# Final combine of a mixture-of-experts layer: high and low parts added by TensorE in one set of 128 columns instead of side by side, and the output written per tile

## The chip, the cores and the metric

The kernel runs on the 8 cores of one Trainium2 chip, each core on its own two sequences, with no traffic between cores. The metric is the device time of the slowest core in microseconds (us). Engines are named as the profile names them: PE is TensorE's matmul, PEld its weight load, DVE VectorE, ACT ScalarE, POOL GpSimd, SP SyncE.

## The reference

For 16 sequences of 256 tokens with 128 channels the reference computes one attention layer with a post-layernorm and one mixture-of-experts layer with a post-layernorm. Only the second half matters here:

```python
expert_inputs = jax.vmap(lambda h, i: h[i])(hidden_states, token_indices)   # top 32 tokens of each of 16 experts
gate = jax.nn.silu(jnp.einsum('becd,edf->becf', expert_inputs, w1))
value = jnp.einsum('becd,edf->becf', expert_inputs, w2)
expert_out = jnp.einsum('becf,efd->becd', gate * value, w3)
weighted = expert_out * expert_weights[..., None]
output = zeros(s, d).at[idx.reshape(-1)].add(weighted)                      # the combine
x = _layernorm(x + output, axis=-1)                                         # the last norm
```

## The kernel before

Each core holds two sequences (b = 0, 1), each in two tiles of 128 tokens (t = 0, 1). The 16 experts with 32 slots each make 512 slots, worked in four quads (q = 0 to 3) of 128 slots. Every engine has its own list of calls, written out by hand; the order in that list is the order on the engine, and semaphores tie the lists together. There is no planner.

For each quad, PE runs `gate_value`, `transpose_hidden` and `expert_down` (line 1005). ACT then writes the weighted result of the quad as its high part in the type float32r (`weighted`, line 440), and DVE writes what is missing to full float32 as a low part, float32r too (`weighted_low`, line 681). Both lie side by side in `yehl[b][:, q, 0:2, :]`, 2 x 128 columns.

`combine(b, q)` (lines 1009 to 1025) puts the slots of a quad back to their tokens. The stationary operand is `place`, a 0/1 matrix of 128 slots x 128 tokens; the moving operand is all 256 columns of `yehl`. So high and low parts go to 256 columns of a PSUM bank of their own (`sum_bank`, line 77), and they accumulate over the four quads. The first term of each sum is x2 itself, also split in high and low, through an identity matrix (line 1020). DVE's `combined` (line 687) then adds the two halves with a `tensor_reduce` into `y3`. The last norm works on `y3`: `sums` (line 578), `moments` (line 582), `variance_eps` (line 586), POOL's `inv_std` (line 265) and `normalise` (line 591) into `outs`. SP sends one DMA for each sequence once both of its tiles are done (line 219).

Near the end PE's list reads: `combine(1, 0)`, `transpose_hidden(1, 3)`, `expert_down(1, 2)`, `combine(0, 0)` to `combine(0, 3)`, `expert_down(1, 3)`, `combine(1, 1)`, `combine(1, 2)`, `keep_warm(1, 0, 2)` (two bf16 matmuls whose result is not used, line 842), `combine(1, 3)`.

Of the kernel before, what the change touches and what calls it, by code (L numbers as in the profile page):

```python
# [17 lines left out]
ALU = mybir.AluOpType  # L18
ACT = mybir.ActivationFunctionType
AX = mybir.AxisListType  # L20
# [7 lines left out]
P = 128  # L28
# [7 lines left out]
def post_ln_layer(nc, shapes, d):  # L36

    B, S, D, M, DH, FF, E, EF, HID = (shapes[n] for n in ("B", "S", "D", "M", "DH", "FF", "E", "EF", "HID"))
    H = D // DH
    T = S // P  # L40
# [6 lines left out]
    Q = E // EQ  # L47
# [6 lines left out]
    with ExitStack() as ctx:  # L54
        def sb(name, shape, dt=F32):
            return ctx.enter_context(nc.sbuf_tensor(name, shape, dt))

        def sem(name):
            return ctx.enter_context(nc.semaphore(name))

        def per_seq(make, name, *args):
            return [make(f"{name}{b}", *args) for b in range(B)]

        bank = ctx.enter_context(nc.psum_tensor("bank", [P, 4 * B, 512], F32))
# [9 lines left out]
        def sum_bank(b, t):  # L74


            return bank[:, (2 + t, t)[b], 0:2 * D]


        ident = sb("ident", [P, P])  # L80
        ident_r = sb("ident_r", [P, P], F32R)
# [38 lines left out]
        y = per_seq(sb, "y", [P, T, D])  # L120
        zhat = per_seq(sb, "zhat", [P, T, D])
        zT = per_seq(sb, "zT", [P, T, P])
        reluT = per_seq(sb, "reluT", [P, T, FC, P])
        y2 = per_seq(sb, "y2", [P, T, D])
        x2 = per_seq(sb, "x2", [P, T, D])
        x2hl = per_seq(sb, "x2hl", [P, T, 2, D], F32R)
        x2T = per_seq(sb, "x2T", [P, T, P])

        stats = [per_seq(sb, f"stats{n}_", [P, T, 6]) for n in range(3)]
        mv = [per_seq(sb, f"mv{n}_", [P, T, 2]) for n in range(3)]  # L130
        ve = [per_seq(sb, f"ve{n}_", [P, T]) for n in range(3)]
        rstd = [per_seq(sb, f"rstd{n}_", [P, T]) for n in range(3)]
# [22 lines left out]
        place = per_seq(sb, "place", [P, Q, S], F32R)  # L155
# [3 lines left out]
        hm = per_seq(sb, "hm", [P, Q, EF])  # L159
        hT = per_seq(sb, "hT", [P, Q, EC, P])  # L160
        yehl = per_seq(sb, "yehl", [P, Q, 2, D], F32R)
        y3 = per_seq(sb, "y3", [P, T, D])
        outs = per_seq(sb, "outs", [P, T, D])


# [14 lines left out]
        s_st = [[sem(f"s_st{b}_{t}") for t in range(T)] for b in range(B)]  # L180
        s_mv = [[sem(f"s_mv{b}_{t}") for t in range(T)] for b in range(B)]
        s_rstd = [[sem(f"s_rstd{b}_{t}") for t in range(T)] for b in range(B)]
        s_zhat = per_seq(sem, "s_zhat"); s_zt_pe = per_seq(sem, "s_zt_pe"); s_zT = per_seq(sem, "s_zT")
        s_up = per_seq(sem, "s_up"); s_relu = per_seq(sem, "s_relu"); s_down = per_seq(sem, "s_down")
        s_y2 = per_seq(sem, "s_y2"); s_x2 = per_seq(sem, "s_x2"); s_x2h = per_seq(sem, "s_x2h"); s_x2l = per_seq(sem, "s_x2l")
# [7 lines left out]
        s_g = per_seq(sem, "s_g"); s_xg = per_seq(sem, "s_xg")  # L193
        s_gv = per_seq(sem, "s_gv"); s_th = per_seq(sem, "s_th"); s_sg = per_seq(sem, "s_sg"); s_hm = per_seq(sem, "s_hm")
        s_ht_pe = per_seq(sem, "s_ht_pe"); s_hT = per_seq(sem, "s_hT")
        s_yp = per_seq(sem, "s_yp"); s_ye = per_seq(sem, "s_ye"); s_yl = per_seq(sem, "s_yl"); s_c = per_seq(sem, "s_c")
        s_y3 = per_seq(sem, "s_y3"); s_fin = per_seq(sem, "s_fin"); s_out = sem("s_out")

        block = ctx.enter_context(nc.Block())

# [1 line left out]
        @block.sync  # L202
        def _(sp):
            sp.dma_start(w_qk[:], d["w_qk"]).then_inc(s_ld_qk, 16)
            sp.dma_start(w_vo[:], d["w_vo"]).then_inc(s_ld_vo, 16)
            sp.dma_start(x_tok[0][:], d["x"][0].rearrange("(t p) d -> p t d", p=P)).then_inc(s_ld_x, 16)
            sp.dma_start(x_tok[1][:], d["x"][1].rearrange("(t p) d -> p t d", p=P)).then_inc(s_ld_x, 16)
            sp.dma_start(wf1[:], d["W1"]).then_inc(s_ld_f1, 16)
            sp.dma_start(cols[:], d["cols"]).then_inc(s_ld_f1, 16)
            sp.dma_start(wf2[:], d["wf2"]).then_inc(s_ld_f2, 16)  # L210
            sp.dma_start(b2r[:], d["b2"].to_broadcast([P, D])).then_inc(s_ld_f2, 16)
            sp.dma_start(rw[:], d["rw"]).then_inc(s_ld_r, 16)
            for q in range(Q):
                quad = slice(q * EQ, (q + 1) * EQ)
                sp.dma_start(wgv[:, quad], d["wgv"][:, quad]).then_inc(s_ld_gv[q], 16)
                sp.dma_start(wdn[:, quad], d["wdn"][:, quad]).then_inc(s_ld_dn[q], 16)
            for b in range(B):
                sp.wait_ge(s_fin[b], T)
                sp.dma_start(d["out"][b].rearrange("(t p) d -> p t d", p=P), outs[b][:]).then_inc(s_out, 16)
            sp.wait_ge(s_out, 16 * B)  # L220


        @block.gpsimd
# [296 lines left out]
        def _(dve):  # L520
# [49 lines left out]
                dve.scalar_tensor_tensor(dst[b][:, t, :], attended(b, t)[:, h, 0:D], rden[b][:, t, h:h + 1],  # L570
                                         src[b][:, t, :], ALU.mult, ALU.add).then_inc(s_done[b], 1)

            norm_of = ((y, s_y, zhat, s_zhat), (y2, s_y2, x2, s_x2), (y3, s_y3, outs, s_fin))

            def sums(n, b, t):
                src, s_src, _, _ = norm_of[n]
                dve.wait_ge(s_src[b], t + 1)
                dve.bn_stats(stats[n][b][:, t, :], src[b][:, t, :]).then_inc(s_st[b][t], 1)

            def moments(n, b, t):  # L580
                dve.wait_ge(s_st[b][t], n + 1)
                dve.bn_aggr(mv[n][b][:, t, :], stats[n][b][:, t, :]).then_inc(s_mv[b][t], 1)  # L582

            def variance_eps(b, t):
                dve.wait_ge(s_mv[b][t], 3)
                dve.tensor_scalar(ve[2][b][:, t:t + 1], mv[2][b][:, t, 1:2], LN_EPS, None, ALU.add).then_inc(s_mv[b][t], 1)  # L586

            def normalise(n, b, t):
                src, _, dst, s_done = norm_of[n]
                dve.wait_ge(s_rstd[b][t], min(2 * n + 2, 5))  # L590
                dve.tensor_scalar(dst[b][:, t, :], src[b][:, t, :], mv[n][b][:, t, 0:1], rstd[n][b][:, t:t + 1],
                                  ALU.subtract, ALU.mult).then_inc(s_done[b], 1)

            def ffn_out(b, t):
# [83 lines left out]
            def weighted_low(b, q):  # L678

                dve.wait_ge(s_ye[b], q + 1)  # L680
                dve.scalar_tensor_tensor(yehl[b][:, q, 1, :], ps(b, 3)[:, 0:D], slot[b][:, 1, q:q + 1],  # L681
                                         yehl[b][:, q, 0, :].bitcast(F32), ALU.mult, ALU.subtract).then_inc(s_yl[b], 1)

            def combined(b, t):

                dve.wait_ge(s_c[b], t + 1)
                dve.tensor_reduce(y3[b][:, t, :], sum_bank(b, t).rearrange("p (n d) -> p d n", n=2), AX.X, ALU.add).then_inc(s_y3[b], 1)

            constants()

# [10 lines left out]
            mask_scores(0, 1)  # L701
            head_sum(0, 0, 1)
            sums(0, 0, 0)
            moments(0, 0, 0)
            denominators(0, 1)
            reciprocals(0, 1)
            head_sum(0, 1, 0)
            normalise(0, 0, 0)
            head_sum(0, 1, 1)
            mask_scores(1, 0)  # L710
            sums(0, 0, 1)
            moments(0, 0, 1)
            mask_scores(1, 1)
            normalise(0, 0, 1)
            denominators(1, 0)
            reciprocals(1, 0)
            head_sum(1, 0, 0)
            head_sum(1, 0, 1)
            sums(0, 1, 0)
            denominators(1, 1)  # L720
            moments(0, 1, 0)
            reciprocals(1, 1)
            head_sum(1, 1, 0)
            head_sum(1, 1, 1)
            normalise(0, 1, 0)
            sums(0, 1, 1)
            moments(0, 1, 1)
# [79 lines left out]
            weighted_low(1, 1)  # L807
            weighted_low(0, 3)
            weighted_low(1, 2)
            combined(0, 0)  # L810
            sums(2, 0, 0)
            combined(0, 1)
            weighted_low(1, 3)
            sums(2, 0, 1)
            moments(2, 0, 0)
            moments(2, 0, 1)
            variance_eps(0, 0)
            combined(1, 0)
            variance_eps(0, 1)
            sums(2, 1, 0)  # L820
            combined(1, 1)
            moments(2, 1, 0)
            sums(2, 1, 1)
            variance_eps(1, 0)
# [9 lines left out]
        def _(pe):  # L834
# [174 lines left out]
            def combine(b, q):  # L1009

                pe.wait_ge(s_place[b], q + 1)
                pe.wait_ge(s_yl[b], q + 1)
                if q == 0:
                    if b == 0:
                        pe.wait_ge(s_ident, 2)
                        pe.wait_ge(s_yl[0], Q)
                    else:
                        pe.wait_ge(s_hm[0], Q)
                    for t in range(T):
                        pe.matmul(sum_bank(b, t), ident_r[:], x2hl[b][:, t].rearrange("p n d -> p (n d)"), start=True, stop=False)  # L1020
                for t in range(T):
                    op = pe.matmul(sum_bank(b, t), place[b][:, q, t * P:(t + 1) * P], yehl[b][:, q].rearrange("p n d -> p (n d)"),  # L1022
                                   start=False, stop=(q == Q - 1))
                    if q == Q - 1:
                        op.then_inc(s_c[b], 1)

            keep_warm(1, 3, 9)

# [107 lines left out]
def build(nc, shapes, arrays):  # L1136

    d = {n: nc.dram_tensor(f"in_{n}", a.shape, F32, kind="ExternalInput").ap() for n, a in arrays.items()}
    d["out"] = nc.dram_tensor("out", arrays["x"].shape, F32, kind="ExternalOutput").ap()
    post_ln_layer(nc, shapes, d)  # L1140
# [45 lines left out]
```

## Time and profile before

| what | value |
|---|---|
| median of 3 runs | 67.0 us (66.48 to 67.35) |
| the profiled execution, its own time | 67.31 us |
| its span on the slowest core (core 7) | 64.9 us, first to last instruction |
| spans of the other cores | 63.9 to 64.7 us |
| granted TensorE clock, mean of each core | 0.974 to 0.998 |
| PE busy on core 7 | 57.9 us (89%) |
| PEld busy | 37.2 us (57%) |
| DVE busy | 42.6 us (66%) |

The profiled execution lies 0.31 us above the median, and its own time 2.4 us above the span. All rows further down are from core 7. A clock of 1.00 is TensorE's full 2.4 GHz. A matmul in plain float32 leaves two records in the trace for each one that the program writes, a float32r matmul and a transpose leave one; both types are printed as f32 in the PE rows. Each PE record has a PEld record beside it.

### The profile page before, as it was taken

To read this page: it belongs to the slowest core of one execution; us is meant where nothing else is said; L and a number is where in the kernel's file an instruction comes from. 1 tells how busy PE (TensorE), PEld (TensorE's weight loads), DVE (VectorE), ACT (ScalarE), POOL (GpSimd) and SP (SyncE) were. 2 spreads that over 40 slices of the span, in tenths; PEclk is the share of its full clock that TensorE was granted. 3 is DMA by queue.
4 is the path that set the end of the run, shared out by engine and by line. 5 is a ranking of instruction groups with operands and counts; after the bars stand their busy time and mean duration, and the time that the engine had idled before them with its cause. 6 is when DMAs were issued, how large, how long until landed. Compare 5 with 4: busy or idle time off the path is not lost.

```text
span 64.6 us, 1404 instructions; the slowest of 8 cores (63.9 to 64.9 us)
## 1 busy us (share of the span) xinstructions
PE 57.6 (89%) x473; PEld 36.8 (57%) x473; DVE 42.6 (66%) x156; ACT 33.3 (52%) x113; POOL 25.9 (40%) x71
## 2 busy tenths in 40 slices
PE   4999999999999999999999999899999999997000
PEld 1327488898979997994523452343734248773000
DVE  0032245279679998249999998999826477269940
ACT  0902049969354495890563549274989458411000
POOL 6950001600413246716786399730398000003730
PEclk9999999999999999999999999999999999999998
DMA  0789799999999999992000000000000000000022
GB/s 0 152 264 166 189 378 355 221 195 284 353 337 231 287 342 411 365 216 112 0 5 0 0 10 0 0 0 0 0 0 10 0 0 0 0 0 0 0 81 81
DMA packets 3542, 8.15 MB, mean 126 GB/s; under 512 B 464, under 2 KB 2256, under 8 KB 3024
## 3 DMA queue, kind: packets, MB, share of 16 engines
q1 hardware_dynamic: 3248, 7.81, 41.1%
q10 hardware_dynamic: 288, 0.26, 1.3%
q8 instruction: 3, 0.05, 0.3%
q14 instruction: 3, 0.02, 0.2%
HBM read 7.81 MB, written 0.26 MB: 125 GB/s over the span
## 4 chain that ended last, share of the span: by engine, by line
PE 59%; DVE 21%; ACT 11%; issue 2%; POOL 2%; POOLq 1%; ACTq 0%
PE bank L842 8%; PE bank L984 6%; PE bank L872 6%; PE bank L1005 5%; PE bank L924 5%; PE bank L909 4%; PE bank L900 4%; ACT slot L419 3%; PE bank L934 3%; PE bank L993 3%; PE bank L1022 3%; DVE left L622 3%; DVE idx L627 3%; PE bank L882 3%; PE bank L891 3%
## 5 line engine op out<-in xcount | busy, mean ns | idle before, releaser
L842 PE MATMUL bank<-const-bfloat16-1.0 128*128 128x512 bf16 x39 | 12.7, 439 | 0.8 <-PEq L1181 0.8
L265 POOL TENSOR_TENSOR rstd<-ve,minus_half 128x1 f32<-128x1 f32 x12 | 6.6, 564 | 10.5 <-DVE ve L586 9.8
L294 POOL TENSOR_SCALAR place<-iota,slot 128x256 fp32r<-128x256 f32 x8 | 7.3, 919 | 4.4 <-ACT slot L419 4.4
L984 PE MATMUL bank<-wgv,xg 128*32 128x512 f32 x64 | 8.1, 600 | 0.0
L842 PEld LDWEIGHTS bank<-const-bfloat16-1.0 128*128 128x128 bf16 x39 | 3.7, 110 | 5.4 <-issue 4.2
L381 ACT ACTIVATE reluT<-bank,cols 128x128 f32<-128x128 f32 x16 | 4.8, 369 | 3.2 <-PE bank L924 3.2
L671 DVE SCALAR_TENSOR_TENSOR sg<-th,bank 128x256 f32<-128x256 f32 x8 | 3.3, 413 | 3.1 <-ACT th L429 3.1
L1005 PE MATMUL bank<-wdn,hT 128*32 128x128 f32 x128 | 4.9, 276 | 0.0
L359 ACT ACTIVATE feat<-bank,negmax 128x128 f32<-128x128 f32 x16 | 4.6, 378 | 0.6 <-DVE negmax L537 0.6
L934 PE MATMUL bank<-wf,reluT 128*128 128x128 f32 x32 | 4.6, 275 | 0.0
L429 ACT ACTIVATE th<-bank 128x256 f32<-128x256 f32 x8 | 3.1, 385 | 2.6 <-PE bank L984 2.4
L924 PE MATMUL bank<-zT,wf 128*128 128x128 f32 x32 | 4.4, 275 | 0.0
L1005 PEld LDWEIGHTS bank<-wdn,hT 128*32 128x32 f32 x128 | 3.3, 109 | 2.0 <-issue 1.3
L872 PE MATMUL bank<-wfeat,xT 128*128 128x256 f32 x16 | 4.2, 384 | 0.1
L261 POOL TENSOR_TENSOR ve<-mv,inner_eps 128x1 f32<-128x1 f32 x4 | 0.8, 190 | 8.9 <-DVE mv L582 8.9
L440 ACT ACTIVATE yehl<-bank,slot 128x128 fp32r<-128x128 f32 x8 | 2.9, 368 | 2.4 <-PE bank L1005 2.3
L253 POOL TENSOR_TENSOR resid<-x_tok,b2r 128x256 f32<-128x256 f32 x2 | 1.4, 728 | 6.9 <-DMA b2r<-in_b 6.9
L537 DVE TENSOR_REDUCE negmax<-bank 128x4 f32<-128x512 f32 x4 | 2.8, 689 | 2.1 <-PE bank L872 2.1
L934 PEld LDWEIGHTS bank<-wf,reluT 128*128 128x128 f32 x32 | 4.1, 194 | 0.0
L924 PEld LDWEIGHTS bank<-zT,wf 128*128 128x128 f32 x32 | 4.0, 194 | 0.0
L681 DVE SCALAR_TENSOR_TENSOR yehl<-bank,slot,yehl 128x128 fp32r<-128x128 f32 x8 | 2.8, 349 | 1.9 <-ACT yehl L440 1.6
L433 ACT ACTIVATE hT<-bank 128x256 f32<-128x256 f32 x8 | 3.1, 383 | 1.9 <-PE bank L993 1.9
(106 smaller groups left out, 124.1 us busy)
## 6 DMA issues: line engine op xcount, KB each, us to landing
wgv<-in_wgv SPq DMA_DIRECT2D x4, 1024.0 KB, 16.0
wdn<-in_wdn SPq DMA_DIRECT2D x4, 512.0 KB, 17.4
xT<-in_xT ACTq DMA_DIRECT2D x2, 128.0 KB, 4.2
x_tok<-in_x SPq DMA_DIRECT2D x2, 128.0 KB, 4.9
wf<-in_W SPq DMA_DIRECT2D x1, 256.0 KB, 5.5
wf<-in_wf SPq DMA_DIRECT2D x1, 256.0 KB, 5.3
out<-outs SPq DMA_DIRECT2D x2, 128.0 KB, 1.9
w_qk<-in_w_qk SPq DMA_DIRECT2D x1, 192.0 KB, 3.7
```

Source lines behind the costliest of these rows:

```text
L265: pool.tensor_tensor(rstd[n][b][:, t:t + 1], ve[n][b][:, t:t + 1], minus_half[:, t:t + 1], ALU.pow).then_inc(s_rstd[b][t], 1)
L294: pool.tensor_scalar(place[b][:, q, :], iota[:], slot[b][:, 0, q:q + 1], None, ALU.is_equal).then_inc(s_place[b], 1)
L359: op = act.activation(feat[b][:, t, f, :], ps(b, 2 * t)[:, f * M:(f + 1) * M], ACT.Exp, bias=negmax[b][:, t, f:f + 1])
L381: op = act.activation(reluT[b][:, t, c, :], ps(b, 2 * t + 1 - pair)[:, n * P:(n + 1) * P], ACT.Relu, bias=cols[:, 2 + c:3 + c])
L429: act.activation(th[b][:, q, :], ps(b, q % 2)[:, 0:EF], ACT.Tanh, scale=0.5).then_inc(s_th[b], 1)
L671: dve.scalar_tensor_tensor(sg[b][:, q, :], th[b][:, q, :], 1.0, ps(b, q % 2)[:, 0:EF], ALU.add, ALU.mult).then_inc(s_sg[b], 1)
L842: pe.matmul(ps(b, n), warm[:, 0:P], warm, start=True, stop=True)
L872: op = pe.matmul(ps(b, 2 * t)[:, n * H * M:(n + 1) * H * M], xT[b][:, t * P:(t + 1) * P], wfeat[:, some].rearrange("p f m -> p (f m)"), st ...
L924: op = pe.matmul(ps(b, 2 * t + 1 - pair)[:, n * P:(n + 1) * P], wf1[:, c * P:(c + 1) * P], zT[b][:, t], start=True, stop=True)
L934: op = pe.matmul(ps(b, 2 * t + 1)[:, 0:D], reluT[b][:, t, c, :], wf2[:, c, :], start=(c == 0), stop=(c == FC - 1))
L984: op = pe.matmul(ps(b, q % 2)[j * CAP:(j + 1) * CAP, :], xg[b][:, e * CAP:(e + 1) * CAP], wgv[:, e].rearrange("p n f -> p (n f)"), start=T ...
L1005: op = pe.matmul(ps(b, 3)[j * CAP:(j + 1) * CAP, 0:D], hT[b][:, q, c, j * CAP:(j + 1) * CAP], wdn[:, q * EQ + j, c, :], start=(c == 0), st ...
```

## The change

The sums of high and low part use the same 128 columns: for every sum there are now two matmuls of 128 moving columns, part 0 and part 1, where there was one of 256, with the same stationary operand issued for each. `combined` and `y3` are gone; `sums` and `normalise` of the last norm read the PSUM bank itself. The semaphore on the end of a sum is one for each tile. SP sends one DMA for each tile: four of 64 KB in place of two of 128 KB.

```diff
-            return bank[:, (2 + t, t)[b], 0:2 * D]
+            return bank[:, (2 + t, t)[b], 0:D]
...
-                sp.wait_ge(s_fin[b], T)
-                sp.dma_start(d["out"][b].rearrange("(t p) d -> p t d", p=P), outs[b][:]).then_inc(s_out, 16)
-            sp.wait_ge(s_out, 16 * B)
+                for t in range(T):
+                    sp.wait_ge(s_fin[b], t + 1)
+                    sp.dma_start(d["out"][b, t * P:(t + 1) * P], outs[b][:, t, :]).then_inc(s_out, 16)
+            sp.wait_ge(s_out, 16 * B * T)
...
-                dve.wait_ge(s_src[b], t + 1)
-                dve.bn_stats(stats[n][b][:, t, :], src[b][:, t, :]).then_inc(s_st[b][t], 1)
+                if n == 2:
+                    dve.wait_ge(s_c[b][t], 1)
+                else:
+                    dve.wait_ge(s_src[b], t + 1)
+                dve.bn_stats(stats[n][b][:, t, :], sum_bank(b, t) if n == 2 else src[b][:, t, :]).then_inc(s_st[b][t], 1)
...
-                dve.tensor_scalar(dst[b][:, t, :], src[b][:, t, :], mv[n][b][:, t, 0:1], rstd[n][b][:, t:t + 1],
+                dve.tensor_scalar(dst[b][:, t, :], sum_bank(b, t) if n == 2 else src[b][:, t, :], mv[n][b][:, t, 0:1], rstd[n][b][:, t:t + 1],
...
-            def combined(b, t):
-
-                dve.wait_ge(s_c[b], t + 1)
-                dve.tensor_reduce(y3[b][:, t, :], sum_bank(b, t).rearrange("p (n d) -> p d n", n=2), AX.X, ALU.add).then_inc(s_y3[b], 1)
...
-                        pe.matmul(sum_bank(b, t), ident_r[:], x2hl[b][:, t].rearrange("p n d -> p (n d)"), start=True, stop=False)
+                        for part in range(2):
+                            pe.matmul(sum_bank(b, t), ident_r[:], x2hl[b][:, t, part], start=(part == 0), stop=False)
                 for t in range(T):
-                    op = pe.matmul(sum_bank(b, t), place[b][:, q, t * P:(t + 1) * P], yehl[b][:, q].rearrange("p n d -> p (n d)"),
-                                   start=False, stop=(q == Q - 1))
+                    for part in range(2):
+                        op = pe.matmul(sum_bank(b, t), place[b][:, q, t * P:(t + 1) * P], yehl[b][:, q, part],
+                                       start=False, stop=(q == Q - 1 and part == 1))
                     if q == Q - 1:
-                        op.then_inc(s_c[b], 1)
+                        op.then_inc(s_c[b][t], 1)
```

On PE, the last stretch before, from `expert_down` of quads (1, 1) and (0, 3) to the end (`yehl`/`place` are the sums over quads, `x2hl`/`ident_r` their first terms, `hm` the transposes, `const` the matmuls without a use):

```order
L1005 MATMUL bank<-wdn,hT 32x128 x16
L1020 MATMUL bank<-x2hl,ident_r 128x256 x2
L1022 MATMUL bank<-yehl,place 128x256 x2
L993 MATMUL bank<-ident,hm 128x128 x2
L1005 MATMUL bank<-wdn,hT 32x128 x8
L1020 MATMUL bank<-x2hl,ident_r 128x256 x2
L1022 MATMUL bank<-yehl,place 128x256 x8
L1005 MATMUL bank<-wdn,hT 32x128 x8
L1022 MATMUL bank<-yehl,place 128x256 x4
L842 MATMUL bank<-const-bfloat16-1.0 128x512 x2
L1022 MATMUL bank<-yehl,place 128x256 x2
```

And the same stretch of PE in the changed kernel:

```order
L999 MATMUL bank<-wdn,hT 32x128 x16
L1015 MATMUL bank<-x2hl,ident_r 128x128 x4
L1018 MATMUL bank<-yehl,place 128x128 x4
L987 MATMUL bank<-ident,hm 128x128 x2
L999 MATMUL bank<-wdn,hT 32x128 x8
L1015 MATMUL bank<-x2hl,ident_r 128x128 x4
L1018 MATMUL bank<-yehl,place 128x128 x16
L999 MATMUL bank<-wdn,hT 32x128 x8
L1018 MATMUL bank<-yehl,place 128x128 x8
L836 MATMUL bank<-const-bfloat16-1.0 128x512 x2
L1018 MATMUL bank<-yehl,place 128x128 x4
```

Nothing changes places; 20 matmuls of 256 columns have become 40 of 128.

On DVE, the last stretch before, from the last `weighted_low` calls (`yehl`) to the end of the program:

```order
L681 SCALAR_TENSOR_TENSOR yehl<-bank,slot,yehl 128x128
L578 BN_STATS stats_0<-y 128x6
L582 BN_AGGR mv_0<-stats_0 128x2 x2
L586 TENSOR_SCALAR ve_0<-mv_0 128x1
L687 TENSOR_REDUCE y<-bank 128x128
L586 TENSOR_SCALAR ve_0<-mv_0 128x1
L578 BN_STATS stats_1<-y 128x6
L687 TENSOR_REDUCE y<-bank 128x128
L582 BN_AGGR mv_1<-stats_1 128x2
L578 BN_STATS stats_1<-y 128x6
L586 TENSOR_SCALAR ve_1<-mv_1 128x1
```

And in the changed kernel:

```order
L684 SCALAR_TENSOR_TENSOR yehl<-bank,slot,yehl 128x128
L581 BN_STATS stats_0<-bank 128x6
L585 BN_AGGR mv_0<-stats_0 128x2 x2
L589 TENSOR_SCALAR ve_0<-mv_0 128x1 x2
L581 BN_STATS stats_1<-bank 128x6
L585 BN_AGGR mv_1<-stats_1 128x2
L581 BN_STATS stats_1<-bank 128x6
L589 TENSOR_SCALAR ve_1<-mv_1 128x1
```

The reduces are gone (two more stood ahead of this stretch), the rest keeps its order, and the statistics read `bank`, which is PSUM.

## Rows read from the trace of the kernel before

**Rows 1.** Span and clock of the cores: first to last instruction, mean granted TensorE clock.

```profile
core 0: 64.7 us, clock 0.996
core 7: 64.9 us, clock 0.974
```

**Rows 2.** Chain of waits, core 7: start us, us, what, number of records.

```profile
53.78 1.01 PE bank L1005 x32
54.79 0.43 PE bank L1020 x2
55.22 0.24 PE bank L1022 x2
55.46 0.22 PE bank L993 x2
55.68 0.57 PE bank L1005 x16
56.25 0.43 PE bank L1020 x2
56.68 0.95 PE bank L1022 x8
57.63 0.57 PE bank L1005 x16
58.21 0.67 PE bank L1022 x4
58.88 0.45 PE bank L842 x2
59.33 0.22 PE bank L1022
...
59.57 0.42 DVE y L687
...
60.32 0.32 DVE y L687
...
61.11 0.67 POOL rstd L265
```

**Rows 3.** Timeline, core 7: start us, us, engine, line, operation, count, idle before.

```profile
58.68 0.35 DVE L681 SCALAR_TENSOR_TENSOR yehl<-bank,slot,yehl 128x128 fp32r<-128x128 f32 x1
...
59.14 0.30 PEld L1022 LDWEIGHTS bank<-yehl,place 128*128 128x128 f32 x2 [0.31 <-issue]
...
59.58 1.10 POOL L265 TENSOR_TENSOR rstd<-ve,minus_half 128x1 f32<-128x1 f32 x2 [9.39 <-DVE ve L586]
...
61.11 1.08 POOL L265 TENSOR_TENSOR rstd<-ve,minus_half 128x1 f32<-128x1 f32 x2 [0.43 <-DVE ve L586]
```

**Rows 4.** Timeline, core 7, SP's queue: output DMAs, and two of the loads.

```profile
61.77 1.23 SPq L219 DMA_DIRECT2D out<-outs  x2
...
0.79 0.39 SPq L204 DMA_DIRECT2D w_qk<-in_w_qk  x1
1.24 0.42 SPq L205 DMA_DIRECT2D w_vo<-in_w_vo  x1
```

**Rows 5.** Timeline, weight loads (PEld) alone: float32r sums, then a float32 stretch.

```profile
56.41 1.02 PEld L1022 LDWEIGHTS bank<-yehl,place 128*128 128x128 f32 x8
...
58.14 0.53 PEld L1022 LDWEIGHTS bank<-yehl,place 128*128 128x128 f32 x4 [0.20 <-issue]
...
22.21 0.97 PEld L924 LDWEIGHTS bank<-zT,wf 128*128 128x128 f32 x8
```

**Rows 6.** Groups by line and shape: busy us, mean ns of one, idle before.

```profile
L1022 PEld LDWEIGHTS bank<-yehl,place 128*128 128x128 f32 x16 | 2.2, 189 | 0.5 <-issue 0.5
L1005 PEld LDWEIGHTS bank<-wdn,hT 128*32 128x32 f32 x128 | 3.3, 109 | 2.0 <-issue 1.3 <-ACT hT L433 0.4
L842 PEld LDWEIGHTS bank<-const-bfloat16-1.0 128*128 128x128 bf16 x39 | 3.7, 110 | 5.4 <-issue 4.2
```

**Rows 7.** Timeline, matmuls (PE) alone: float32 with 256 moving columns.

```profile
9.06 1.03 PE L872 MATMUL bank<-wfeat,xT 128*128 128x256 f32 x4
```

**Rows 8.** One line's instructions, ns min/median/max, of lines 1022, 872 and 578.

```profile
L1022 PE MATMUL bank<-yehl,place x16: 278/282/386, 55.1 to 59.4; 128*128 128x256 f32 x16
...
L872 PE MATMUL bank<-wfeat,xT x16: 379/379/763, 6.1 to 13.7; 128*128 128x256 f32 x16
...
L578 DVE BATCH_NORM_STATS2 stats<-y x12: 279/294/295, 16.5 to 60.7; 128x6 f32<-128x128 f32 x12
```

**Rows 9.** Groups by line and shape, DVE: one operation from SBUF and from PSUM.

```profile
L616 DVE MAX8 val<-left 16x8 f32<-16x256 f32 x6 | 2.4, 399 | 0.0
...
L616 DVE MAX8 val<-bank 16x8 f32<-16x256 f32 x2 | 0.8, 415 | 0.0
```

**Rows 10.** Stretches, core 7: length, busy time by engine, clock, DMA share, GB/s.

```profile
56.00:57.60 1.60, 1.60 (x26) 1.29 (x16) 0.39 (x2) 0.46 (x2) 0.00 (x0) 1.00 0.00 0
57.60:59.60 2.00, 2.00 (x25) 1.29 (x24) 1.85 (x9) 0.37 (x1) 0.02 (x1) 1.00 0.04 8
...
62.70:63.35 0.65, 0.00 (x0) 0.00 (x0) 0.00 (x0) 0.00 (x0) 0.00 (x0) 0.50 0.67 192
63.35:64.10 0.75, 0.00 (x0) 0.00 (x0) 0.00 (x0) 0.00 (x0) 0.00 (x0) 0.50 0.61 175
```

**Rows 11.** Output DMAs of line 219, from issue to landing.

```profile
DMA to landing us min/median/max: 1.9/1.9/1.9
```

More of the change, by code:

```diff
@@ L161, in post_ln_layer @@
         yehl = per_seq(sb, "yehl", [P, Q, 2, D], F32R)
-        y3 = per_seq(sb, "y3", [P, T, D])
         outs = per_seq(sb, "outs", [P, T, D])
@@ L195, in post_ln_layer @@
         s_ht_pe = per_seq(sem, "s_ht_pe"); s_hT = per_seq(sem, "s_hT")
-        s_yp = per_seq(sem, "s_yp"); s_ye = per_seq(sem, "s_ye"); s_yl = per_seq(sem, "s_yl"); s_c = per_seq(sem, "s_c")
-        s_y3 = per_seq(sem, "s_y3"); s_fin = per_seq(sem, "s_fin"); s_out = sem("s_out")
+        s_yp = per_seq(sem, "s_yp"); s_ye = per_seq(sem, "s_ye"); s_yl = per_seq(sem, "s_yl"); s_c = [[sem(f"s_c{b}_{t}") for t in range(T)] for b in range(B)]
+        s_fin = per_seq(sem, "s_fin"); s_out = sem("s_out")
         block = ctx.enter_context(nc.Block())
@@ L571, in head_sum @@
                                          src[b][:, t, :], ALU.mult, ALU.add).then_inc(s_done[b], 1)
-            norm_of = ((y, s_y, zhat, s_zhat), (y2, s_y2, x2, s_x2), (y3, s_y3, outs, s_fin))
+            norm_of = ((y, s_y, zhat, s_zhat), (y2, s_y2, x2, s_x2), (None, None, outs, s_fin))
             def sums(n, b, t):
                 src, s_src, _, _ = norm_of[n]
-                dve.wait_ge(s_src[b], t + 1)
-                dve.bn_stats(stats[n][b][:, t, :], src[b][:, t, :]).then_inc(s_st[b][t], 1)
+                if n == 2:
[3 more added lines that the diff above has]
+                dve.bn_stats(stats[n][b][:, t, :], sum_bank(b, t) if n == 2 else src[b][:, t, :]).then_inc(s_st[b][t], 1)
             def moments(n, b, t):
@@ L809, in _ @@
             weighted_low(1, 2)
-            combined(0, 0)
             sums(2, 0, 0)
-            combined(0, 1)
             weighted_low(1, 3)
@@ L817, in _ @@
             variance_eps(0, 0)
-            combined(1, 0)
             variance_eps(0, 1)
             sums(2, 1, 0)
-            combined(1, 1)
             moments(2, 1, 0)
```

## The prediction

> **What bounds the kernel now.** I read the cores first: all eight lie within 1 us at nearly full clock [rows 1], so core 7 speaks for the kernel. Then the chain of waits from 54 us on, where the change acts [rows 2]. From 53.78 to 59.55 us it is PE alone, one piece against the next with no other engine between them: the quads' down matmuls, the transposes, and all 20 float32r matmuls of the combine. PE is the bound there, at full clock [rows 10]. After 59.55 the chain changes: DVE reduces (0.42 us), statistics, a second reduce (0.32 us), then POOL's powers from 61.11, the last `normalise`, a DMA. So a microsecond added to PE ahead of 59.5 is paid whole, and one taken from DVE after 59.55 is won whole.
>
> One wait stands beside PE: the last `weighted_low` runs 58.68 to 59.03, and PE's weight load for the last sums starts at 59.14, while the second unused bf16 matmul ends its streaming only near 59.27 [rows 2, 3]. PE and that wait are level within about 0.1 us, so PE work added between 58.2 and 59.2 is not hidden by it.
>
> **PE: 20 more matmuls.** 20 matmuls of 256 columns become 40 of 128, with 40 weight loads in place of 20. No row shows a float32r matmul with 128 moving columns. What one costs in a stream is the larger of two paces, streaming and weight loading.
>
> Streaming: a record of a float32r matmul with 256 columns lasts 282 ns; a float32 one with 256 columns lasts 379 ns and they follow at (1.03 - 0.379)/3 = 0.217 us, which is 512 steps at 2.4 GHz, two for each column and record [rows 7, 8]. The float32r stream of x8 follows at (1.02 - 0.189)/7 = 0.119 us, near the 0.107 that 256 steps take, one for each column [rows 5, 6]. Halving the columns would bring streaming to about 0.053 us if that rate holds.
>
> Weight loading: the load of `place` takes 189 ns with 128 columns, while a float32 load with 32 columns takes 109 ns [rows 6]. The 96 columns between them cost 80 ns, 0.83 ns each, so 128 columns hold the loading path for 107 ns; the rest is latency, which overlaps. In the float32 stretch, loads of the same 128 columns follow at (0.97 - 0.189)/7 = 0.112 us, and in the combine at 0.119 and (0.53 - 0.189)/3 = 0.114 [rows 5]. Nothing in the code lets the second matmul of a pair keep the weights of the first.
>
> So weight loading, which now just fits under 256 streamed columns, becomes the pace: 0.115 us for each of the 40, between 0.107 and 0.119. The lower bound for an unseen case is 0.053 (the load is somehow not the pace), the upper 0.217 (128 columns at four steps each take as long as 256 at two). I take 0.115 since the load is the same instruction on the same operand and its pace is in the rows.
>
> The sum for PE: 14 of the 20 stand ahead of the last `expert_down`, 4 between it and the bf16 pair, 2 in `combine(1, 3)`. Fourteen shift everything behind them. Waits that could absorb them do not: the last `weighted_low` is fed by that `expert_down` and moves with it. The next four delay the bf16 pair and the last sums. Of the last two, one delays tile 0; the other delays tile 1, whose statistics come 0.3 us after tile 0's in any case. 19 x 0.115 = **+2.2 us** (ends: 0 and 19 x (2 x 0.217 - 0.119) = +6.0).
>
> The Trainium skill's page TensorE: Matmul & The Clock Gate, section Back-to-back issue gap, says that a stream of weight load and matmul pairs with 128 columns sustains about 81 ns each. By it the sum for PE would be 19 x (0.162 - 0.119) = +0.8 us, an estimate; the rows' 0.112 to 0.119 for 4-byte weights speak against it, and it is a rival below.
>
> **DVE: the reduces.** Four go. Those of sequence 0 ran under PE and free nothing on the path. Those of sequence 1 are in the chain with 0.42 and 0.32 us [rows 2]: **-0.74 us**. POOL must have done sequence 0's powers: now 59.58 to 60.68, that is until 2.0 us after the last `weighted_low` starts, and the pair for sequence 1 starts 0.43 us later [rows 3]. With PE later by five matmuls against that `weighted_low`, tile 0 of sequence 1 ends 1.4 us after it starts, its power is due 0.8 us later, at 2.2: POOL is just free, so the gain stays whole. Where PE loses little, POOL is next, and the gain shrinks to 0.43 us.
>
> `bn_stats` (294 ns now, from SBUF [rows 8]) and `normalise` now read PSUM. The same operation from PSUM and from SBUF differs by 415 - 399 = 16 ns [rows 9]; three such stand on the path: **+0.05 us**, between 0 and 0.1.
>
> **SP: four issues, four small transfers.** An issue takes 0.39 us, the next starts 0.45 after it [rows 4]; the size of the transfer makes no difference there. The four tiles are normalised within about 1.1 us of each other: with the first done at 0, the others at about 0.3, 0.6 and 1.1. SP's issues then start at 0, 0.45, 0.9 and 1.4, so the last waits some 0.3 us on the queue: **+0.3 us** (0 to 0.4). Its transfer is half as long: the 128 KB now keep the DMA engines busy in a stretch of 0.65 to 0.75 us out of 1.9 to landing [rows 10, 11], so half saves about **-0.3 us** (0 to -0.35). The first three transfers are done before the last and cost nothing.
>
> The Trainium skill's page DMA: Bandwidth & Descriptors, section Anatomy of one DMA, puts a fixed cost of about 2 us on each DMA, whatever its size, most of it the write's receipt. The 1.9 us here agree in size. By that rule the half transfer saves 0.15 us, an estimate, and the sum would be 0.15 us higher.
>
> **Sum.** 2.2 - 0.74 + 0.05 + 0.3 - 0.3 = +1.5 us on the profiled execution's 67.31 us, so 68.8. The median of the runs is 67.0, 0.3 lower, and the forecast for a median is 67.0 + 1.5 = **68.5 us**. The likeliest case's own range is 67.8 to 69.2.
>
> **The rivals.**
>
> *Streaming at float32's rate.* A float32r matmul of 128 columns takes four steps for each column, and a pair 0.43 us where 256 columns took 0.119. For it: the weight load of float32r is priced like float32's, so the type alone doesn't give the single-step rate, and only 256-column matmuls are seen at that rate in the whole trace (lines 968, 1020, 1022). Against it: it remains one record. Time: +6.0 - 0.74 + 0.05 = +5.3, so **72.3 us**. Chance 0.26.
>
> *Not slower: the second load is cheap.* If PE does not pay 0.107 us for each load (the bf16 load of the same shape takes 110 ns in place of 189 [rows 6], so the loading path can be faster), a pair costs 0.107 to 0.162 and PE gains or loses next to nothing: -0.2 to +0.8 us. POOL then holds the tail, with -0.43 in place of -0.74. Sum: -0.6 to +0.3, **66.4 to 67.3 us**. It decides from 0.09 us for each matmul downward: there 19 more cost under 1.2 us and the total stays within 0.8 us of now. The skill's 81 ns lies here. Chance 0.18.
>
> *The change does less than it says.* If PE had slack ahead of 57.6 us that the chain doesn't show, a part of the fourteen would vanish: `expert_down(1, 3)` needs `weighted_low(1, 2)`, done at 57.07, and starts at 57.56, so 0.4 us of PE's work is ahead of need, not behind it; slack there would have to be a wait, and there is none. Chance 0.04, about 67.8.
>
> **How the numbers follow.** The likeliest case has 0.52. A measurement of this kernel tells about 2% (1.3 us) from no change; slower by that means over 68.3. The likeliest case is centred on 68.5 and lies above 68.3 in about six of ten; with the float32 rate that gives 0.31 + 0.26 = 0.57 slower. Within 2%: the rest of the likeliest, the cheap load, the slack, 0.40. Faster by 2% (under 65.7) would need PE to lose nothing and the transfers to gain as well: 0.03. The range takes the likeliest case and the float32 rate with what the price of 0.217 may miss: 67.3 to 72.7; left out is the cheap load, most of it, under 0.2.
>
> **What would show it.** PE records of lines 1015 and 1018 of about 222 to 282 ns that follow at 0.11 to 0.12 us show the forecast; records of 380 ns at 0.21 the float32 rate; a pace under 0.09 the cheap load. The last sums' end should move from 59.6 to about 61.8 us. On DVE no reduce, statistics of 0.29 to 0.32 us directly behind PE, POOL's second pair 0.8 us after the first tile's sum in place of 1.56. On SP four issues 0.45 apart, the last some 0.3 us after its `normalise`. The forecast is wrong if PE's loads overlap in another way than in the stretches before, or if reading PSUM costs DVE over 0.1 us each.

## The result and the profile after

| | before | after |
|---|---|---|
| median of 5 runs | 66.72 us (66.48 to 67.35) | 67.65 us (67.53 to 69.15) |
| ratio to before | 1 | 1.0106, 95% interval 1.0064 to 1.0148 |

The change makes the kernel slower, by 0.9 us between the medians and by 1.1% by the ratio, which is 0.7 us (0.4 to 1.0). That is more than the noise and less than 2%; the forecast was +1.5 us, to 68.5. In the three later groups of runs the kernel before had medians of 66.99, 67.15 and 67.05 us, from 17, 31 and 23 runs, which speaks for the smaller figure.

The ratio leaves out the profiled execution of the changed kernel (69.15 us), in which one core was disturbed (core 6, a span of 67.4 us, 1.7 us late before the stretch discussed here begins), while its other seven cores span 65.1 to 65.6 us; all rows of after come from core 0 (65.3 us, clock 0.982). Cores start and drift by some tenths, so I compare lengths from fixed points, not clock times. The first point is the start of the two down matmul groups that come ahead of the first combine, the second is the start of the last `weighted_low`. In the kernel before the first lies at 53.78 and the second at 58.68 us [rows 2, 3].

The chain of waits of after: start us, length us, what ended last, records.

```profile
53.20 1.01 PE bank L999 x32
54.21 0.59 PE bank L1015 x4
54.80 0.45 PE bank L1018 x4
55.26 0.24 PE bank L987 x2
55.49 0.57 PE bank L999 x16
56.07 0.59 PE bank L1015 x4
56.66 1.78 PE bank L1018 x16
58.45 0.62 PE bank L999 x16
59.06 0.02 issue
59.09 0.38 ACT yehl L440
59.46 0.02 issue
59.49 0.35 DVE yehl L684
59.84 0.20 DVE stats L581
60.04 0.22 DVE mv L585 x2
60.26 0.07 DVE ve L589
60.33 0.07 issue
60.40 1.08 POOL rstd L265 x2
61.48 0.06 issue
61.55 0.55 POOL rstd L265
```

Two things are to be seen. Up to the last down matmuls (58.45) it is PE alone, as before, but the combine's pieces are longer: 0.59 for 0.43, 0.45 for 0.24, again 0.59 for 0.43, and 1.78 for 0.95 [rows 2]. After that the chain no longer follows PE. It goes over ACT and DVE to POOL, which works from 60.40 almost without a pause; the last combine and the bf16 pair are not in it.

The timeline of after at the same place, with the weight loads of the bf16 pair and of the last sums, the statistics that wait for these sums, and POOL: start us, us, engine, line.

```profile
59.90 0.12 PEld L836 LDWEIGHTS bank<-const-bfloat16-1.0 128*128 128x128 bf16 x2
...
60.13 0.63 PEld L1018 LDWEIGHTS bank<-yehl,place 128*128 128x128 f32 x4
60.16 0.75 PE L1018 MATMUL bank<-yehl,place 128*128 128x128 f32 x4
...
60.40 2.21 POOL L265 TENSOR_TENSOR rstd<-ve,minus_half 128x1 f32<-128x1 f32 x4 [10.77 <-DVE ve L589]
60.72 0.30 DVE L581 BATCH_NORM_STATS2 stats<-bank 128x6 f32<-128x128 f32 x1 [0.27 <-PE bank L1018]
...
61.33 0.13 DVE L589 TENSOR_SCALAR ve<-mv 128x1 f32<-128x1 f32 x1
```

Before, POOL did two powers, waited 0.43 us and did two more [rows 3]. Now all four run in 2.21 us. The third one's input is ready at 61.46, POOL is free at 61.48, and the power starts at 61.55: PE with DVE, and POOL, arrive together. In the experiments below where the input came early, all four took 2.11 to 2.12 us, so here POOL still waited 0.1 us for DVE.

Two rows are still needed from the kernel before (core 7, timeline): the load of the bf16 pair, and the last two `normalise`, which end at 62.57 us:

```profile
58.71 0.12 PEld L842 LDWEIGHTS bank<-const-bfloat16-1.0 128*128 128x128 bf16 x2
...
61.81 0.76 DVE L591 TENSOR_SCALAR outs<-y,mv,rstd 128x128 f32<-128x128 f32 x2
```

And after, core 0: the last `normalise` by the timeline, then lines 594 and 219 with their durations (ns, min/median/max) and starts, and the DMAs' landing.

```profile
62.65 0.41 DVE L594 TENSOR_SCALAR outs<-bank,mv,rstd 128x128 f32<-128x128 f32 x1
...
L594 DVE TENSOR_SCALAR outs<-bank,mv,rstd x4: 379/402/410, 61.5 to 62.6; 128x128 f32<-128x128 f32 x4
L219 SPq DMA_DIRECT2D out<-outs x4: 347/430/432, 62.0 to 63.3; - x4
...
DMA to landing us min/median/max: 1.5/1.6/1.6
```

With these rows the account is:

| stretch | before (core 7) | after (core 0) | difference |
|---|---|---|---|
| down matmuls to last `weighted_low` | 4.90 | 6.29 | +1.39 |
| `weighted_low` to the end of POOL's powers | 3.51 | 3.12 | -0.39 |
| from there to the end of the last `normalise` | 0.38 | 0.45 | +0.07 |
| from there to the start of the last output issue | 0.03 | 0.24 | +0.2 |
| issue to landing | 1.9 | 1.6 | -0.3 |
| sum | | | +1.0 |

Up to the start of the last output issue the eight cores of either trace agree with these lengths within 0.05 us; only the landing varies, from 1.8 to 2.1 us before and from 1.5 to 1.7 after. The sum lies near the +0.93 us of the medians and at the upper end of what the ratio allows. By the ratio's middle, 0.7, some 0.3 us of it are not found again in the runs, and in nine of the eleven timed versions below, too, the ratio lies 0.3 to 0.6 us under what the stretch from the down matmuls to the landing gives. Why stays open.

### The profile page after: what moved, and what is told of

It reads as the page before. It is cut to its first block, busy times and chain, and to the rows that moved or that the text cites. A ratio compares the mean times of both kernels' runs of the same rounds, so it can differ in the third digit from the quotient of the medians.

```text
span 67.4 us, 1442 instructions; the slowest of 8 cores (65.1 to 67.4 us)
## 1 busy us (share of the span) xinstructions
PE 61.2 (91%) x493; PEld 40.0 (59%) x493; DVE 41.4 (61%) x152; ACT 33.3 (49%) x113; POOL 25.8 (38%) x71
## 4 chain that ended last, share of the span: by engine, by line
PE 56%; DVE 20%; ACT 10%; DMA 6%; issue 2%; POOL 0%; ACTq 0%
PE bank L866 7%; DMA w_qk<-in_w_qk 6%; PE bank L978 6%; PE bank L1018 5%; PE bank L999 5%; PE bank L918 5%; PE bank L903 4%; PE bank L894 4%; PE bank L876 3%; ACT slot L419 3%; PE bank L928 3%; PE bank L987 3%; DVE left L625 3%; DVE idx L630 3%; PE bank L885 3%
## 5 line engine op out<-in xcount | busy, mean ns | idle before, releaser
L866 PE MATMUL bank<-wfeat,xT 128*128 128x256 f32 x16 | 5.1, 451 | 0.1
L1018 PE MATMUL bank<-yehl,place 128*128 128x128 f32 x32 | 4.4, 281 | 0.0
L1018 PEld LDWEIGHTS bank<-yehl,place 128*128 128x128 f32 x32 | 4.0, 192 | 0.3 <-issue 0.2
```

Of the source, the lines that this page charges most:

```text
L866: op = pe.matmul(ps(b, 2 * t)[:, n * H * M:(n + 1) * H * M], xT[b][:, t * P:(t + 1) * P], wfeat[:, some].rearrange("p f m -> p (f m)"), st ...
```

## The experiments

Four kernels ran in one group, four in the next, four in the last. Each group has its own runs of the kernel before, and each ratio is to those. So versions of different groups are compared by their ratios, each taken of 67 us.

**1. The pace by itself.** Seven bursts behind PE's last matmul, written to an idle bank:

```diff
+            free = bank[:, 4, :]
+            flat = yehl[1][:, 3].rearrange("p n d -> p (n d)")
+            for _ in range(16):
+                pe.matmul(free[:, 0:256], place[1][:, 3, 0:128], flat, start=True, stop=True)
+            for _ in range(16):
+                pe.matmul(free[:, 0:128], place[1][:, 3, 0:128], flat[:, 0:128], start=True, stop=True)
...
```

> The changed kernel with seven bursts of 16 float32r matmuls behind PE's last one, into a PSUM bank that nothing reads (stationary columns x moving columns): 128x256, 128x128, 128x192, 64x128, 64x256, 32x128, 32x192. Its own time means nothing; the pace inside a burst is what is read. Theory L (the weight load sets the pace at 128 moving columns, streaming costs one step of 1/2.4 ns for each moving column): 0.112 us for 128x256, 128x128 and 128x192 alike; 64x128 and 32x128 near 0.055 to 0.06; 64x256 and 32x256-like bursts 0.11; 32x192 0.08. Theory S (a float32r matmul below 256 moving columns streams at two steps for each column): 128x128 0.11, 128x192 0.16, 64x128 and 32x128 still 0.11, 32x192 0.16.

Measured: weight loads of the bursts in their order (timeline, PEld, core 0, clock 1.00). The pace is the length less one load, divided by 15.

```profile
61.25 1.98 PEld L1134 LDWEIGHTS bank<-yehl,place 128*128 128x128 f32 x16
63.15 1.88 PEld L1136 LDWEIGHTS bank<-yehl,place 128*128 128x128 f32 x16
64.94 1.87 PEld L1138 LDWEIGHTS bank<-yehl,place 128*128 128x128 f32 x16
66.73 1.06 PEld L1140 LDWEIGHTS bank<-yehl,place 128*64 128x64 f32 x16
67.72 1.80 PEld L1142 LDWEIGHTS bank<-yehl,place 128*64 128x64 f32 x16
69.50 1.06 PEld L1144 LDWEIGHTS bank<-yehl,place 128*32 128x32 f32 x16
70.52 1.41 PEld L1146 LDWEIGHTS bank<-yehl,place 128*32 128x32 f32 x16
```

| stationary x moving columns | pace, us |
|---|---|
| 128 x 256 | 0.119 |
| 128 x 128 | 0.113 |
| 128 x 192 | 0.112 |
| 64 x 128 | 0.062 |
| 64 x 256 | 0.111 |
| 32 x 128 | 0.063 |
| 32 x 192 | 0.087 |

(One load is taken as 0.19 us with 128 columns, 0.14 with 64, 0.11 with 32. The 0.14 is an estimate that lies between the other two in proportion to the columns.)

With 128 stationary columns the pace hardly moves between 128 and 256 moving columns. Halve the stationary columns, and 128 moving columns go at 0.062. So the weight load set the pace; the rival S, with 0.16 for 192 columns and 0.11 for 64 x 128, is out. Where the load is not the pace, the matmuls of 128, 192 and 256 moving columns follow at 0.063, 0.087 and 0.111: each 4 to 10 ns above what one step of 2.4 GHz for each moving column takes (0.053, 0.080, 0.107), and far from two steps. So the single-step rate holds below 256 columns too. The bursts repeat the same stationary operand, and every matmul still pays for its load. The burst of 32 x 256 that theory L mentions was not among the seven; 64 x 256 stands for it. This also settles the prediction's rival of streaming at float32's rate.

The Trainium skill, TensorE: Matmul & The Clock Gate, section LDWEIGHTS (loading the stationary operand), prices a load by its columns, P / 1.2 ns. That gives 107 ns for 128 columns, and the runs agree: 0.112 to 0.113 of pace, and about half of it, 0.062, with half the columns.

**2. Half the matmuls.** The loops over the parts run over the high part only; the low parts are left out of the sums.

```diff
-                    for part in range(2):
+                    for part in range(1):
```

> The changed kernel with the low parts of expert results and of x2 left out of the sums: 20 float32r matmuls of 128 columns in place of 40. It undoes the count and keeps the shape. If each costs 0.11 us whatever its 128 or 256 columns, PE comes back to the kernel before: the stretch from the pair of down matmuls to the last one falls from 5.25 to about 3.8 us and the time is 1.4 us under the changed kernel, at 66.2, some 0.4 under the kernel before. If the loss lay elsewhere (reading PSUM, DMAs), it stays near 67.6.

Measured: 65.96 us, ratio 0.9805 (0.9731 to 0.988). By the ratios that is 2.0 us (1.4 to 2.6) under the changed kernel and 1.3 us under the kernel before, more than the expected 1.4 and 0.4. The chain of its slowest core, core 4:

```profile
53.65 1.01 PE bank L999 x32
54.66 0.37 PE bank L1015 x2
55.03 0.23 PE bank L1018 x2
...
56.44 0.89 PE bank L1018 x8
57.34 0.62 PE bank L999 x16
```

The stretch from the down matmuls to the last one is 3.69 us, against 5.25 in the changed kernel and 3.85 before. So the fourteen more matmuls in this stretch cost 5.25 - 3.69 = 1.56 us, 0.111 each, and the old fourteen became 0.16 us cheaper in all when they went from 256 to 128 columns. All of PE's loss is their number. The rest of the gain over the changed kernel lies behind the last `weighted_low`: by the trace the powers end 0.1 us earlier, and the last output issue starts 0.03 us behind its `normalise` in place of 0.24.

**3. The reduces alone.** The kernel before, its last norm fed by half of the bank.

```diff
-                dve.bn_stats(stats[n][b][:, t, :], src[b][:, t, :]).then_inc(s_st[b][t], 1)
+                dve.bn_stats(stats[n][b][:, t, :], sum_bank(b, t)[:, 0:D] if n == 2 else src[b][:, t, :]).then_inc(s_st[b][t], 1)
...
-            combined(1, 0)
...
-            combined(1, 1)
```

> The kernel before with the four reduces left out: the last norm reads the high halves of the sums from PSUM (low halves are left out of the result, PE still computes them in 256 columns). Nothing but the DVE part of the change. Theory P (behind the last weighted_low, POOL's four powers run back to back and end 3.1 us after it starts, so the two reduces of 0.74 us on the chain give only 0.4, and normalise from PSUM takes 0.06 back): 0.3 to 0.4 us under the kernel before. Rival, as the prediction had it (the reduces are won whole): 0.7 under.

Measured: 66.63 us, ratio 0.995 (0.9915 to 0.9985), 0.34 us under its runs of before. Its slowest core, core 6, by the timeline:

```profile
58.48 0.35 DVE L684 SCALAR_TENSOR_TENSOR yehl<-bank,slot,yehl 128x128 fp32r<-128x128 f32 x1 [0.82 <-ACT yehl L440]
...
59.37 0.30 DVE L581 BATCH_NORM_STATS2 stats<-bank 128x6 f32<-128x128 f32 x1
59.39 2.11 POOL L265 TENSOR_TENSOR rstd<-ve,minus_half 128x1 f32<-128x1 f32 x4 [9.39 <-DVE ve L589]
```

POOL's four powers run without a gap and end 3.02 us behind the `weighted_low`, where they ended 3.51 before. The interval reaches from -0.1 to -0.6 us: it holds theory P's 0.3 to 0.4 and not the whole 0.7. The third power's input is ready 0.3 us before POOL is free for it. So with PE's work unchanged the reduces give 0.49 us in the rows, near the 0.43 that the prediction named for this case.

**4. The reduces, with less POOL.** Two of POOL's powers in one instruction:

```diff
+                pool.tensor_tensor(rstd[2][b][:], ve[2][b][:], minus_half[:], ALU.pow).then_inc(s_rstd[b][0], 1)
```

> As no_reduce, with POOL's two powers of sequence 0 done by one instruction on 128x2 values (0.55 us of POOL saved). Theory P: POOL is free 0.5 us earlier, the rest of the reduces' gain comes out: another 0.35 us, 0.7 under the kernel before. Rival (POOL is not the bound there): the same time as no_reduce.

Measured: 66.35 us, ratio 0.9885 (0.9843 to 0.9927), 0.77 us under before by the ratio. That is theory P's figure, but the trace does not support its working. Core 0, from the timeline and the chain of waits:

```profile
59.79 0.72 POOL L271 TENSOR_TENSOR rstd<-ve,minus_half 128x2 f32<-128x2 f32 x1 [9.59 <-DVE ve L593]
...
60.48 1.16 POOL L265 TENSOR_TENSOR rstd<-ve,minus_half 128x1 f32<-128x1 f32 x2
...
61.68 0.41 DVE outs L601
```

The merged power takes 0.72 us where one takes 0.55, and it starts later because it needs both tiles. The last `normalise` ends at 62.09, 3.41 us behind the `weighted_low` (58.68), only 0.06 us better than in experiment 3; in this chain DVE's own `normalise` follow each other. So freeing POOL hands the end to DVE. The intervals of 3 and 4 overlap, and what the rest of the difference of their ratios is stays open.

**5 and 6. The output per tile alone, and undone.** The SP part of the change put on the kernel before, and taken out of the changed one.

```diff
-                sp.wait_ge(s_fin[b], T)
-                sp.dma_start(d["out"][b].rearrange("(t p) d -> p t d", p=P), outs[b][:]).then_inc(s_out, 16)
+                for t in range(T):
+                    sp.wait_ge(s_fin[b], t + 1)
+                    sp.dma_start(d["out"][b, t * P:(t + 1) * P], outs[b][:, t, :]).then_inc(s_out, 16)
```

> The kernel before with the output sent per tile alone (four DMAs of 64 KB). From the changed kernel's trace: an issue to landing takes 1.6 us in place of 1.9, and the last issue waits up to 0.3 us for SP's queue. Theory: they cancel, within 0.1 us of the kernel before. Rival (the per-tile output is a gain of its own that hid a larger loss on PE): 0.3 us under.

> The changed kernel with the output sent per sequence again. Theory as for tile_out_only: within 0.1 us of the changed kernel, 67.5 to 67.8. Rival: 0.3 us above it.

Measured: on the kernel before 66.74 us, ratio 0.9936 (0.9893 to 0.998), 0.4 us under before (0.1 to 0.7). In the changed kernel the output per sequence has the ratio 1.0089 (1.0051 to 1.0127), no different from the 1.0106 of the changed kernel. The expected time was within 0.1 us of the kernel before, and within 0.1 us of the changed kernel. The two answers do not agree well; a gain of 0.1 to 0.3 us fits both intervals. The trace of tile_out_only (core 0) shows both terms:

```profile
L220 SPq DMA_DIRECT2D out<-outs x4: 348/434/443, 60.8 to 62.2; - x4
...
DMA to landing us min/median/max: 1.6/1.6/1.7
```

Landing is 1.6 to 1.7 us in place of 1.8 to 2.1 over the cores of the kernel before (1.9 on core 7 [rows 11]), and the last issue starts 0.24 us behind the last `normalise`, where it was 0.03. In the rows the two terms nearly cancel, as expected. The time of tile_out_only asks for a gain beyond that, the time of seq_out for none; whether there is a small one stays open.

**7 and 8. Is PE or POOL the end of the changed kernel?** The bf16 pair dropped, with POOL as it is, and with the merged power.

```diff
             combine(1, 2)
-            keep_warm(1, 0, 2)
             combine(1, 3)
```

> The changed kernel without the two bf16 matmuls ahead of the last combine: 0.45 us less PE behind the last expert_down, POOL as it is. Theory (POOL's four powers run back to back there and hold the end): the same time as the changed kernel, 67.6 to 67.8, and 0.2 to 0.4 above merged_no_pair. Rival (PE holds the end, as the prediction's sum over 19 matmuls had it): 0.4 us under the changed kernel.

> The changed kernel with POOL's two powers of sequence 0 in one instruction (0.38 us less POOL by the run before) and without the two bf16 matmuls ahead of the last combine (0.45 us less PE). Theory (behind the last weighted_low PE and POOL are level within 0.05 us, so that both have to shrink): 0.3 to 0.4 us under the changed kernel, 67.3. Rival (the tail is not where the changed kernel loses or wins): 67.6 as the changed kernel.

Measured: no_pair 67.38 us, ratio 1.0069 (1.0034 to 1.0104); merged_no_pair 67.5 us, ratio 1.0057 (1.0027 to 1.0086). By time neither is told apart from the other or from the changed kernel, and the 0.2 to 0.4 us expected between the two did not show. The traces tell more. No_pair, core 0:

```profile
59.88 0.35 DVE L684 SCALAR_TENSOR_TENSOR yehl<-bank,slot,yehl 128x128 fp32r<-128x128 f32 x1 [0.93 <-ACT yehl L440]
...
60.79 2.12 POOL L265 TENSOR_TENSOR rstd<-ve,minus_half 128x1 f32<-128x1 f32 x4 [10.79 <-DVE ve L589]
60.83 0.30 DVE L581 BATCH_NORM_STATS2 stats<-bank 128x6 f32<-128x128 f32 x1
```

The statistics of sequence 1 start 0.95 us behind the `weighted_low`, 0.28 earlier than in the changed kernel (59.49 to 60.72), but POOL ends 3.03 behind it, only 0.09 earlier. Those 0.09 us are the ones that POOL had waited in the changed kernel; then POOL holds the end, and the rest of the PE time taken away is not paid out. With the merged power the last `normalise` ends 3.41 us behind, 0.16 better than the changed kernel's 3.57. The expected 0.3 to 0.4 us is not there; as in experiment 4 the merge was worth less than I had priced it. It also brings the four tiles closer together for SP: the last output issue starts 0.24 us behind the last `normalise`, against 0.05 in no_pair.

**9 to 12. A version that beats both.** The pace and the waits say where extra matmuls cost least: behind the last `weighted_low`. So sequence 0 keeps 256 columns and its reduces, which PE's work covers. Sequence 1 is summed in 128 columns without reduces, and its combine of quad 0 moves behind the last `expert_down`.

```diff
-            return bank[:, (2 + t, t)[b], 0:D]
+            return bank[:, (2 + t, t)[b], 0:(2 * D, D)[b]]
...
             expert_down(0, 3)
-            combine(1, 0)
             transpose_hidden(1, 3)
...
             expert_down(1, 3)
+            combine(1, 0)
             combine(1, 1)
             combine(1, 2)
-            keep_warm(1, 0, 2)
             combine(1, 3)
```

> A version meant to beat both. Sequence 0 keeps 256 columns and its reduces, which PE covers; sequence 1 is summed in 128 columns, without reduces; combine(1, 0) stands behind expert_down(1, 3), so that its matmuls no longer delay the last weighted_low; no bf16 pair. By the pace of 0.11 to 0.12 us for each matmul: the last weighted_low starts 0.4 us earlier than in the kernel before (0.67 us of PE less ahead of it, 0.25 of that lost to a wait for weighted_low(1, 1)), and the last power ends 3.5 us behind it as before: 0.4 us under the kernel before, 66.5. If the extra matmuls of sequence 1 are not hidden, the same time as before.

Measured: 66.47 us, ratio 0.9927 (0.9887 to 0.9967), 0.5 us under before. On its core 0 the last `weighted_low` starts 4.56 us behind the down matmuls (53.83 to 58.39), 0.34 earlier than the 4.90 of before. The powers end 3.62 us behind it, 0.1 later than the expected 3.5.

Then the first terms of sequence 1 went back into PE's gap ahead of the last transposes, by a call `combine(1, 0, first=True)` that issues these four matmuls alone:

```diff
             expert_down(0, 3)
+            combine(1, 0, first=True)
             transpose_hidden(1, 3)
```

> As mixed_late, with the first terms of sequence 1 (four matmuls on x2, which wait for nothing late) moved back into PE's gap of 0.36 us ahead of the last transposes. PE then has 0.5 us less behind the last weighted_low; that one starts 0.1 us later. The powers end about 3.2 us behind it in place of 3.6: 0.3 us under mixed_late, 66.2. If POOL holds the end there already, the same as mixed_late.

Measured: 66.24 us, ratio 0.9875 (0.9816 to 0.9933). Its trace, core 0, has POOL nearly level with PE once more, powers ending 3.18 us behind the `weighted_low`, as expected. But that `weighted_low` starts 4.84 us behind the down matmuls, 0.28 later than in mixed_late where 0.1 was expected, and by time the two versions are not told apart.

```profile
57.98 0.35 DVE L687 SCALAR_TENSOR_TENSOR yehl<-bank,slot,yehl 128x128 fp32r<-128x128 f32 x1
58.89 2.27 POOL L266 TENSOR_TENSOR rstd<-ve,minus_half 128x1 f32<-128x1 f32 x4 [9.33 <-DVE ve L592]
```

Last, the outputs of tile 1 went to ACT's queue, on the kernel before and on mixed_first:

```diff
+            for b in range(B):
+                act.wait_ge(s_fin[b], 2)
+                act.dma_start(d["out"][b, P:2 * P], outs[b][:, 1, :]).then_inc(s_out, 16)
```

> The kernel before with the output per tile, where SP sends tile 0 and ACT tile 1 of each sequence. In tile_out_only the last issue starts 0.24 us behind the last normalise, since SP's queue is busy with the one before. Theory: this wait goes, 0.1 to 0.2 us under tile_out_only, 0.5 under the kernel before. Rival: ACT's issue comes as late for reasons of its own, and nothing changes against tile_out_only.

> mixed_first with the output on two queues as in tile_out_two_queues: both gains, 0.1 to 0.2 us under mixed_first, 66.0 to 66.1, 1.0 us under the kernel before.

Measured: tile_out_two_queues 66.43 us, ratio 0.9934 (0.9891 to 0.9977), the same ratio as with SP alone; in its trace the last issue starts 0.03 us behind the last `normalise` in place of 0.24, too little for the runs to show. Mixed_first_two_queues 65.97 us, ratio 0.9821 (0.9759 to 0.9883): 1.1 to 1.2 us under the kernel before, and the lowest of all that computes the whole result, though not told apart from mixed_first. Against tile_out_two_queues, which sends its output in the same way, the mixed combine is 0.8 us faster, and the intervals do not overlap; their traces show 0.3 to 0.4 of it. The mixed versions also leave out the bf16 pair; what the kernel before would gain by that alone was not tried.

## Why the prediction was right or wrong

The direction was right, and 67.65 lies inside the stated range. The size was not: +1.5 us forecast, +0.7 measured by the ratio and +0.9 between the medians, and the likeliest case's own range of 67.8 to 69.2 misses it. The step that failed is the term for PE, 19 x 0.115 = +2.2 us. The rows give +1.7 in its place: 1.39 ahead of the last `weighted_low` and 0.34 behind it.

**Weight loading as the pace: right.** Forecast 0.115 us for each 128-column matmul, measured 1.78 / 16 = 0.111 in the chain and 0.113 in the burst. The rival at float32's rate and the cheap load were both excluded by experiment 1. The Trainium skill's 81 ns for a pair of weight load and matmul with 128 columns (TensorE: Matmul & The Clock Gate, section Back-to-back issue gap) would have been the cheap load's time, and the runs show 0.112.

**The price of the fourteen: too high.** 14 x 0.115 = 1.6 was added, 1.39 was measured, 0.1 each. The working added new records at full price and credited nothing for the old ones. Experiment 2 separates the two: the new fourteen cost 1.56 us, and the old fourteen became 0.16 us cheaper, as they now stream half the columns. The two ends of the prediction's own sum did take off the 0.119 that a matmul of 256 columns had cost; in that form its middle would have been 19 x (0.230 - 0.119) = 2.1. This part is 0.2 us.

**The price of the five behind the `weighted_low`: too high.** They were charged 5 x 0.115 = 0.58. In the rows the first reader of tile 0's sum starts 0.89 us behind the last `weighted_low` before (59.57 - 58.68) and 1.23 behind it after (60.72 - 59.49), 0.34 later. The four ahead of the bf16 pair delay the pair's load by 0.38 (from 0.03 to 0.41 behind the `weighted_low`); the fifth costs nothing more. One reason stands in the rows: before, the load of the last sums started at 59.14, 0.11 behind the end of the last `weighted_low` and 0.43 behind the pair's first load; after, it starts 0.29 behind the end of the `weighted_low` and only 0.23 behind the pair's. So before, PE was still waiting there for `weighted_low`, and the added work took up that wait. The prediction had called the two level within 0.1 us and put the hidden part at nothing. This part is another 0.2 us; how it divides between that wait and the shorter streaming of the last sums is not shown.

**"POOL is just free, so the gain stays whole": right, with little to spare.** POOL was free at 61.48, 2.0 us behind the `weighted_low` as computed, and the third power's input came at 61.46. From the first reader of tile 0's sum to the third power it was 1.54 us before and is 0.83 after: 0.71 less, for the 0.74 - 0.03 that the reduces and PSUM were put at. Less delay on PE would have helped little, as no_pair shows: POOL lets the powers end 0.1 us earlier and no more. And no_reduce shows the other half of the statement, that the gain shrinks where PE loses little: 0.49 us in the rows, for a forecast of 0.43.

**The output: near.** +0.3 and -0.3 were to cancel. In the rows they are +0.2 and -0.3 on core 7's base of 1.9, up to 0.1 us for the gap; experiments 5 and 6 leave open whether the runs gain more. The Trainium skill's fixed cost of about 2 us (DMA: Bandwidth & Descriptors, section Anatomy of one DMA — SWDGE (gpsimd) path) is stated there for DMAs issued by GpSimd; these are issued by SP, and the half-size ones land after 1.6.

**Reading PSUM: about right in sum, wrong in place.** The median `normalise` went from 340 ns to 402, four times the 16 ns of [rows 9]; `bn_stats` did not change (a median of 294 ns from either). On the path it was 0.07 for the 0.05 forecast.

The two parts of the PE term and the output add to 0.5 us, the gap between the forecast and the rows. A further 0.3 us lies between the rows and the ratio, and its cause is open.

## What to carry to other kernels

For a stream of matmuls the larger of two paces counts, weight load by stationary columns and streaming by moving columns; splitting a float32r matmul of 256 columns into two of 128 with the same stationary operand doubles the loads and so nearly doubles the cost (0.95 us for 8 became 1.78 for 16). When new records replace old ones, price the whole group before and after, since the old ones may get cheaper, and take off what a wait beside the engine already held it back. At the end of a kernel lay out every chain that ends there with its slack, and take the maximum after all edits: the reduces were worth 0.7 us with PE later, and 0.5 with PE as it was, because POOL came next. And extra work is cheap where another engine holds the end: the mixed version uses 128 columns only for the sequence whose reduces were on the path, and puts its matmuls behind the last result that the other engines wait for.

## What the runs showed of the hardware

A float32r matmul streams one moving column in about one 2.4 GHz step below 256 columns too (a pace of 0.087 us for 192 columns with 32 stationary ones, where one step each takes 0.080). Its record still says 275 ns for 128 columns where it says 282 for 256 [rows 8], so the length of one PE record does not tell the streaming of these shapes; the pace of a burst does. The row of after, core 0:

```profile
L1018 PE MATMUL bank<-yehl,place x32: 272/275/415, 54.6 to 60.6; 128*128 128x128 f32 x32
```

One power on POOL takes 0.55 us for 128x1 values and 0.72 for 128x2: a second column costs 0.17 us, so the fixed part is most of it. An output DMA of 64 KB landed 1.5 to 1.8 us after its issue, one of 128 KB 1.8 to 2.1 after.
